# Experts' logits: W2's rounded halves as the stationary block, the activations' halves streaming, four transposes behind

### What does this kernel compute?

```python
def _L0_ffn_ref(x, U, V, W1, b1, W2, b2):       # x (4, 512, 512), U (8, 512, 64), V (8, 64, 512)
    h = jax.nn.relu(jnp.einsum('bsd,de->bse', x, W1) + b1)                  # W1 (512, 512)
    alpha = jax.nn.softmax(jnp.einsum('bse,ek->bsk', h, W2) + b2, axis=-1)  # W2 (512, 8)
    vx = jnp.einsum('krd,bsd->bskr', V, x)
    uvx = jnp.einsum('kdr,bskr->bskd', U, vx)
    return jnp.einsum('bsk,bskd->bsd', alpha, uvx)
x = _layernorm(x + _L0_attn_ref(x, ...), axis=-1)
x = _layernorm(x + _L0_ffn_ref(x, ...), axis=-1)
```

### What does the change do?

`W2` is loaded unpadded, rounded by ScalarE into columns 0 to 7 of the padded block, and its rest goes to columns 8 to 15 (VectorE), once. In each group ScalarE also copies every block of the ReLU's result rounded, and GpSimd subtracts to make the low half. TensorE holds the padded `W2` block stationary and streams the 512 tokens of either half, 8 products for each group in place of 32. The result has experts in rows and tokens in columns; ScalarE copies the bank to SBUF, and after `vx` tile 1 four transposes turn it into bank `wt`. VectorE adds the two column groups with the bias in two operations in place of one.

```diff
-        w2_pad = sb("w2_pad", [P, KT, P])
+        w2_pad = sb("w2_pad", [P, KT, P], F32R)
+        w2_raw = sb("w2_raw", [P, KT, K_EXP])
+        ht_hi, ht_lo = sb("ht_hi", [P, KT, T], F32R), sb("ht_lo", [P, KT, T], F32R)
+        lt = sb("lt", [P, T])
...
 # sync
-            sp.dma_start(w2_pad[:, :, 0:K_EXP], W2.rearrange("(a p) n -> p a n", p=P)).then_inc(w2_in, 16)
+            sp.dma_start(w2_raw[:], W2.rearrange("(a p) n -> p a n", p=P)).then_inc(w2_in, 16)
...
 # gpsimd, between the roots of norm 1 and those of norm 2
+                for n in range(KT):
+                    pool.wait_ge(h_hi_done, (g - 1) * KT + n + 1)
+                    nc.gpsimd.tensor_tensor(ht_lo[:, n, :], ht[:, n, :], ht_hi[:, n, :].bitcast(F32),
+                                            ALU.subtract).then_inc(h_lo_done, 1)
...
 # scalar
                 for n in range(KT):
                     act.wait_ge(h_proj, g * KT + n + 1)
                     nc.scalar.activation(ht[:, n, :], AB[n][:], ACT.Relu, bias=car.b1_col[:, n:n + 1]).then_inc(h_done, 1)
+                    act.wait_ge(h_done, g * KT + n + 1)
+                    nc.scalar.activation(ht_hi[:, n, :], ht[:, n, :], ACT.Copy).then_inc(h_hi_done, 1)
+                if g == 0:
+                    act.wait_ge(w2_in, 16)
+                    nc.scalar.activation(w2_pad[:, :, 0:K_EXP], w2_raw[:], ACT.Copy).then_inc(w2_hi_done, 1)
+                act.wait_ge(logits_t, g + 1)
+                nc.scalar.activation(lt[:], LB[:], ACT.Copy).then_inc(lt_done, 1)
                 act.wait_ge(a_less_top, g + 1)
...
 # vector
+                if g == 0:
+                    dve.wait_ge(w2_hi_done, 1)
+                    nc.vector.tensor_tensor(w2_pad[:, :, K_EXP:2 * K_EXP], w2_raw[:], w2_pad[:, :, 0:K_EXP].bitcast(F32),
+                                            ALU.subtract).then_inc(w2_lo_done, 1)
                 dve.wait_ge(logits, g + 1)
-                nc.vector.tensor_tensor(alpha[:], LB[:].rearrange("p (t n) -> p t n", t=CH)[:, :, 0:K_EXP],
+                by_token = WT[0][:].rearrange("p (t n) -> p t n", t=CH)
+                nc.vector.tensor_tensor(alpha[:], by_token[:, :, 0:K_EXP],
                                         car.b2_row[:].rearrange("p (a k) -> p a k", a=1).broadcast_to([P, CH, K_EXP]),
+                                        ALU.add).then_inc(a_joined, 1)
+                dve.wait_ge(a_joined, g + 1)
+                nc.vector.tensor_tensor(alpha[:], by_token[:, :, K_EXP:2 * K_EXP], alpha[:],
                                         ALU.add).then_inc(a_biased, 1)
...
 # tensor
                 vx_tile(0)
                 if g == 0:
-                    pe.wait_ge(w2_in, 16)
-                pe.wait_ge(h_done, (g + 1) * KT)
-                for t in range(CH):
-                    for n in range(KT):
-                        mm = nc.tensor.matmul(LB[:, tokens(t)], ht[:, n, tokens(t)], w2_pad[:, n, :],
-                                              start=(n == 0), stop=(n == KT - 1))
-                mm.then_inc(logits, 1)
+                    pe.wait_ge(w2_lo_done, 1)
+                for n in range(KT):
+                    pe.wait_ge(h_lo_done, g * KT + n + 1)
+                    nc.tensor.matmul(LB[:], w2_pad[:, n, :], ht_hi[:, n, :], start=(n == 0), stop=False)
+                    mm = nc.tensor.matmul(LB[:], w2_pad[:, n, :], ht_lo[:, n, :], start=False, stop=(n == KT - 1))
+                mm.then_inc(logits_t, 1)
...
                 vx_tile(1)
+                pe.wait_ge(lt_done, g + 1)
+                blocks(WT[0], [lt[:, tokens(t)] for t in range(CH)], logits)
                 vx_tile(2)
```

More of the change, by code:

```diff
@@ L1105, in experts @@
         h_proj, h_done, logits, vx = sem("h_proj"), sem("h_done"), sem("logits"), sem("vx")
+        w2_hi_done, w2_lo_done = sem("w2_hi_done"), sem("w2_lo_done")
+        h_hi_done, h_lo_done = sem("h_hi_done"), sem("h_lo_done")
+        logits_t, lt_done, a_joined = sem("logits_t"), sem("lt_done"), sem("a_joined")
         a_biased, a_topped, a_less_top, a_exp = sem("a_biased"), sem("a_topped"), sem("a_less_top"), sem("a_exp")
@@ L1162, in _ @@
         def _(dve):
-            nc.vector.memset(w2_pad[:], 0.0).then_inc(zeroed, 1)
+            nc.vector.memset(w2_pad[:].bitcast(F32), 0.0).then_inc(zeroed, 1)
             def add_tile(g, t):
```

### What does the profiler show before the change?

The page is one execution under the profiler, slowest core; times in us unless marked ns, Lnnn a source line. Parts: engine busy times, 40 slices in busy tenths (PEclk is TensorE's granted clock), DMA queues, the critical chain, the costliest instruction groups (busy, mean ns, idle before and its releaser), DMA issues. The chain is left out here.

```text
span 1354.4 us, 20436 instructions
## 1 busy us (share of the span) xinstructions
PE 1332.7 (98%) x8224; PEld 1147.3 (85%) x8224; DVE 810.2 (60%) x1554; ACT 459.1 (34%) x1370; POOL 255.2 (19%) x238
## 2 busy tenths in 40 slices
PE   8999999999999999999999999999999999899998
PEld 6788888888888888888888888888888888778886
DVE  6556656556666565666666565666655656745554
ACT  5333333343333433333324333433333333411210
POOL 3111411132112311231114111221122011300000
PEclk9999999999999999999999999999999999999999
DMA  6000100000000100010001000010000200000000
GB/s 202 17 0 1 56 1 16 1 24 31 17 1 24 32 17 1 18 38 16 1 0 55 1 16 1 25 32 16 1 24 24 63 32 1 1 1 31 32 32 31
DMA packets 35357, 31.74 MB, mean 23 GB/s; under 512 B 7616, under 2 KB 28096, under 8 KB 35264
## 3 DMA queue, kind: packets, MB, share of 16 engines
q1 hardware_dynamic: 35264, 30.44, 7.4%
HBM read 26.24 MB, written 4.19 MB: 22 GB/s over the span
## 5 line engine op out<-in xcount | busy, mean ns | idle before, releaser
L845 PE MATMUL p<-wvg_hi,xt_hi 128*128 128x512 f32 x512 | 210.3, 411 | 0.0
L847 PE MATMUL p<-wvg_hi,xt_lo 128*128 128x512 f32 x512 | 201.2, 393 | 0.0
L846 PE MATMUL p<-wvg_lo,xt_hi 128*128 128x512 f32 x512 | 200.3, 391 | 0.0
L494 ACT ACTIVATE v_tok<-p 128x256 f32<-128x256 f32 x128 | 49.8, 389 | 338.5 <-PE p L847 338.5
L653 DVE SCALAR_TENSOR_TENSOR gate<-th,p 128x256 f32<-128x256 f32 x128 | 53.9, 421 | 172.6 <-ACT th L498 169.2
L845 PE MATMUL p<-xt_hi,wsqk_hi 128*128 128x512 f32 x380 | 148.4, 391 | 0.0
L846 PE MATMUL p<-xt_lo,wsqk_hi 128*128 128x512 f32 x380 | 148.2, 390 | 0.0
L847 PE MATMUL p<-xt_hi,wsqk_lo 128*128 128x512 f32 x380 | 147.8, 389 | 0.0
L440 POOL TENSOR_TENSOR orstd<-ovar,minus_half 128x8 f32<-128x8 f32 x32 | 52.4, 1639 | 453.1 <-DVE ovar L775 453.1
L434 POOL TENSOR_TENSOR v_lo<-v_tok,v_hi 128x256 fp32r<-128x256 f32 x96 | 84.1, 889 | 195.9 <-ACT v_hi L503 195.9
L847 PEld LDWEIGHTS p<-wvg_hi,xt_lo 128*128 128x128 f32 x512 | 96.3, 188 | 22.6
(11 more groups left out here) (203 smaller groups left out, 2808.5 us busy)
## 6 DMA issues: line engine op xcount, KB each, us to landing
raw<-in_L_attn_Wv SPq DMA_DIRECT2D x32, 128.0 KB, 2.4
raw<-in_L_attn_Wg SPq DMA_DIRECT2D x32, 128.0 KB, 2.8
raw<-in_L_attn_Wo SPq DMA_DIRECT2D x16, 256.0 KB, 2.7
out<-acc SPq DMA_DIRECT2D x16, 256.0 KB, 2.3
acc<-in_L_attn_hidden_states SPq DMA_DIRECT2D x3, 1024.0 KB, 7.8
raw<-in_L_attn_Ws SPq DMA_DIRECT2D x8, 256.0 KB, 2.7
raw<-in_L_attn_Wq SPq DMA_DIRECT2D x8, 256.0 KB, 2.8
raw<-in_L_attn_Wk SPq DMA_DIRECT2D x8, 256.0 KB, 3.2
```

The source lines that it names most:

```text
L494: nc.scalar.activation(v_tok[:, c, :], PB[bk][:, 0:VW], ACT.Copy).then_inc(v_done, 1)
L845: nc.tensor.matmul(out_, lh, rh, start=(k == 0), stop=False)
L846: nc.tensor.matmul(out_, lh, rl, start=False, stop=False)
L847: last = nc.tensor.matmul(out_, ll, rh, start=False, stop=(k == n - 1))
```

### How fast was the old version?

| | before |
|---|---|
| time, median of 3 (lowest to highest) | 1357.42 us (1356.29 to 1358.87) |
| profiled execution, its time | 1356.15 us |
| its span | 1354.4 us |
| TensorE matmuls busy | 1332.7 us (98%), 8224 of them |
| VectorE busy | 810.2 us (60%) |
| ScalarE busy | 459.1 us (34%) |
| GpSimd busy | 255.2 us (19%) |
| granted TensorE clock, mean | 0.997 of full |
| wait of TensorE in the last 165 us, all causes | 1.2 us, once, at the start of the experts |

### What did the forecast say?

TensorE was taken to bound the experts' stretch. Issuing 1.2 us less a group, with a wait of about 0.3 us, leaves 0.9 us, 3.6 us over four groups: 1353.8 us, range 1352.2 to 1356.0.

### What happened to the run time?

The kernel needs nearly the same time, 0.25% less.

| | before | after |
|---|---|---|
| time, median of 10 (lowest to highest) | 1356.53 us (1355.14 to 1358.87) | 1352.80 us (1351.07 to 1354.58) |
| span of the profiled execution | 1354.4 us | 1350.7 us |
| TensorE matmuls busy, records | 1332.7 us, 8224 | 1328.9 us, 8144 |
| VectorE busy | 810.2 us | 822.1 us |
| ScalarE busy | 459.1 us | 472.1 us |

The ratio of the times is 0.9975, with a 95% interval of 0.9968 to 0.9983: 3.7 us less by the medians. The spans differ by 3.7 us too.

The account below looks back on a forecast made before the run.

Parts of the forecast that it names:

- TensorE bounds the stretch: Experts' stretch: TensorE waits for nothing inside a group, so issuing less comes off the end once for each of four groups.
- Issue saving: Logits on TensorE: 3.49 us removed, eight products of 1.85 us and four transposes of 0.44 us added, 1.2 us saved a group.
- The operands are there in time: Before the logits: GpSimd's last low half ends near 1204.6, while TensorE wants the last block only at 1205.8.
- The later softmax makes TensorE wait for the first weighted tiles: Behind the logits: softmax chain grows by about 0.22 us; TensorE waits about 0.3 us for the second weighted tile.
- The sum: All four groups: 0.9 us gained a group, 3.6 us in all, for a time of 1353.8 us.
- The way to the other side: GpSimd's subtractions slow beside VectorE's normalisation, or operands late: TensorE stands 1.5 us a group, 1359 us; slower by over 0.2%: 0.05.

### Why was the prediction right?

The main cause of the measured gain is that the logits' products hold TensorE for 1.82 us a group in place of 3.49, against 0.35 us of new transposes. TensorE has no idle time inside a group, so this comes off the end four times, less what it newly waits for. The time went from 1356.53 to 1352.80 us, at a mean granted clock of 0.997 in both profiles.

**TensorE bounds the stretch: right.** The distance from group to group fell from 39.86 us to 38.78, and rose to 40.23 in a run with the swap in full fp32, where the four transposes came behind logits that took about as long as the old ones.

**Issue saving, forecast 1.2 us a group: right, a little small.** The rows after give 3.49 - 1.82 - 0.35 = 1.32 us. A product was put at 0.231 us, from a stretch that included a change of type, and is 0.227; the transposes were priced by a pair followed by another pair, 0.44 us, where four followed by a rounded product take 0.35.

The saving needs both parts of the change. With W2 stationary but W2 and `h` both in full fp32 the kernel took 1357.46 us, 0.1% more than the kernel before: a column costs nearly the same, 1.70 ns in 16 products of 128 columns (3.49 us) and about 1.64 ns in 4 of 512 (some 3.35 us). The Trainium skill, "FP8 and Floating Point Precision", section "TensorE Precision Notes", says that true fp32 is four passes through the array. The runs agree with it: 1.70 ns a column is 3.8 times the 0.227 us / 512 = 0.44 ns of the rounded type, and 1.64 ns is 3.7 times. With the halves but without the swap it took 1356.71 us, no gain, since 32 products of only 128 columns take 0.110 us each and not a quarter of 0.227 us; what holds them there is open. So rounding makes a column cheap, and the swap makes the products wide enough to profit.

**The operands are there in time: right for `h`, missed for W2.** GpSimd's low half of the last block was forecast for 1204.6 and ended at 1204.69. In the first group the copied bank was in SBUF 1.9 us before its transposes (1207.55 against 1209.47). W2's own halves were left out of the sum. ScalarE makes the high half behind the fourth ReLU, VectorE's subtraction of 128 x 32 elements then met GpSimd's and took 1.26 us, and TensorE started the logits of the first group 0.3 us late. With the high half made after the first ReLU it took 0.18 us, and the first group gained 0.67 us, where the others gained 0.23 from the shorter softmax made in the same run: 0.44 us was the price of this miss, once. The rows of the first group say the same: its logits held TensorE for 2.25 us from when they were due, and not 1.82.

**The later softmax makes TensorE wait for the first weighted tiles, forecast 0.3 us a group, leaving 0.9: right, a little large.** The first weighted tile began 1.82 us after the bias sum (1210.11 to 1211.93), as forecast (1.59 + 0.22). The groups behind the first gained 1.07 us, not 0.9. With the softmax shortened by two operations, about 0.44 us, the waits disappeared and these groups gained 0.23 us more, which with 1.07 is the full 1.30 of issue. So the wait cost 0.23 us a group. It lies at the second weighted tile, as forecast: in the second group the turning of the first began on time, at 1251.47, and that of the second 0.60 us behind it in place of 0.44.

**The sum: 3.6 us forecast, 3.8 measured in the stretch.** The two small errors have opposite signs: 3 x 0.17 us more than forecast in the later groups, and 0.3 us less in the first. They cancel in part, so the sum is nearer than its terms. The time itself was forecast as 1353.8 us, 3.6 below a median of 1357.42; from the 1356.53 of ten runs the same 3.6 give 1352.9, beside 1352.80 measured.

**The way to the other side, GpSimd beside VectorE: the slowing is real and costs almost nothing.** Four normalisation passes that took 1.92 us took 4.85 beside GpSimd's subtractions. With this work added to the kernel before, unused, the group distances stayed within 0.01 us, the last stretch to the end grew by 0.09 us, and the time was 1356.43 us beside 1355.93, within noise. Nobody wants those passes until TensorE turns the tiles, in the second group 14 us after they are done, so their slack takes it. Only the W2 subtraction of the first group had no slack.

### What carries over to other kernels?

For an engine that never idles, count what it is made to issue, and price a product by its type and its width together: here neither the cheaper type on narrow products nor the wide product in full fp32 gained anything, and both together halved the stage. When the result then comes later or turned, look for the first instruction that waits on the chain behind it; here a run with 0.44 us cut out of that chain got the whole 1.3 us. Give one-time preparation an early place in the queues, before the work that shares its path begins.

### What did the runs show of the hardware?

An operation of VectorE with its operands in SBUF, started while GpSimd subtracted, ended only after that subtraction had. VectorE's 128 x 32 subtraction started 0.08 us after a GpSimd subtraction, and ended at 1204.74, 0.05 us after that one had ended (1204.69); alone it took 0.18 us. A normalisation pass took 0.54 us alone and 1.51 us beside a subtraction: one from 1236.88 to 1238.39 beside a subtraction that ended at 1238.11, the next from 1238.31 to 1239.83 beside one that ended at 1239.56. The Trainium skill, "SBUF — State Buffer", section "Who interferes with whom", says that the port pair the two share is an exclusive lock, taken by a VectorE operation with two SBUF inputs against a GpSimd operation that reads SBUF, and by `tensor_scalar` in a mode with two ports; these runs agree on both kinds of operation (1.26 against 0.18 us, and 4.85 against 1.92 us for four passes); which mode the passes ran in, no row shows. GpSimd itself lost little: its subtraction took 1.28 to 1.30 us where it started alone, and 1.34 to 1.50 where a pass of VectorE was under way.

The stretch ahead of the experts varied by more than the change gains in a group: in code that was the same, the experts' first ReLU started between 1192.42 and 1193.87 us in the six profiles, one of each kernel. The ten runs of the kernel before alone lie between 1355.14 and 1358.87 us. Distances between groups inside the stretch repeated to 0.01 us where TensorE had the same work (39.79 and 39.80, 39.86 and 39.85), and were the better measure.
